# A latent-attention block on one core: GpSimd's rope goes ahead of the last unit's low half, and merged weights get two homes

### What is the reference?

```python
q  = rms_norm(xn @ wq_a.T, q_norm_w) @ wq_b.T        # 32 heads, 128 plain + 64 roped columns
kv = xn @ wkv_a.T                                    # 64 latent + 64 roped key columns, shared by the heads
kv_up = rms_norm(kv_c, kv_norm_w) @ wkv_b.T          # per head 128 key + 128 value columns
scores = (q_nope . k_nope + rope(q_pe) . rope(k_pe)) / sqrt(192), causal
s = softmax(scores) @ v  @ wo.T
g = silu(xn @ W_base.T + b_base + lora_out)          # 8 experts of rank 16, the best two weighted
```

### What does the change do?

Three things are moved. GpSimd's `rope` of unit u is now followed by the low half of unit u - 1; before, it was followed by the low half of u. In a step, the low part of the rope weights now comes behind the rope; before, it came first. The merges of an iteration, which were fillers at steps 29 and 30, are at 16 and 29. As the merge at 16 falls into the output projection that still reads the iteration before's merged weights, odd iterations keep theirs in space of the transposed input, which is no longer needed then.

```diff
-M_STEPS = [29, 30]
+M_STEPS = [16, 29]
...
+        def merged_slot(p):
+
+            high, low = (Mh2, Ml2) if p // GP % 2 else (Mh, Ml)
+            return high[:, p % GP, :], low[:, p % GP, :]
...
+        Mh2, Ml2 = xTh[:, 1:1 + GP, 0:D], xTl[:, 1:1 + GP, 0:D]
...
-                        mm = pe.matmul(dst[:, :], src[:, t % NQ * P:(t % NQ + 1) * P], (Mh, Ml)[b][:, j, :],
+                        mm = pe.matmul(dst[:, :], src[:, t % NQ * P:(t % NQ + 1) * P], merged_slot(GP * g + j)[b],
...
-                    act.activation(Mh[:, i % GP, :], src[:, :], ACT.Identity, scale=kvs[:, 0:1]).then_inc(s_hi, 1)
+                    act.activation(merged_slot(i)[0], src[:, :], ACT.Identity, scale=kvs[:, 0:1]).then_inc(s_hi, 1)
...
-                pool.wait_ge(s_ql, W(it, u, UPI))
-                if u % 4 == 1 and u > 4 and u // 4 + 1 < NP:
+                pool.wait_ge(s_ql, W(it, u - 1, UPI))
+                if u % 4 == 2 and u // 4 + 1 < NP:
                     pool.wait_ge(s_wr, W(it, u // 4 + 2, GP))
                 pool.wait_ge(s_sw[i], W(it, 32 * (u // AHEAD), 32 * UPI // AHEAD))
                 pool.tensor_tensor(q32[i][KL:P, :], q32[i][KL:P, :], CQ[KL:P, :], ALU.mult)
                 pool.tensor_tensor(qs[i][KL:P, :], qs[i][KL:P, :], SQ[KL:P, :], ALU.mult).then_inc(s_qv, 1)
                 pool.wait_ge(s_qv, W(it, u + 1, UPI))
                 pool.tensor_tensor(q32[i][KL:P, :], q32[i][KL:P, :], qs[i][KL:P, :], ALU.add).then_inc(s_qa, 1)
-                low_query(it, u)
+                pool.wait_ge(s_qa, W(it, u + 1, UPI))
+                low_query(it, u - 1)
...
             def step(it, k, s):
+                if k == 0 and s == 1:
+                    low_query(it, 2)
+                for kind, i in fillers(k, s - 1) if s else fillers(k - 1, SPI - 1) if k else ():
+                    if kind == "q":
+                        rope(it, i)
+                if k == NI - 1 and s == SPI - 12:
+                    low_query(it, NU - 1)
                 for kind, i in fillers(k, s):
                     if kind == "A":
                         rope_weights(it, i)
-                if k == 0 and s in (1, 4):
-                    low_query(it, 2 + s // 4)
-                for kind, i in fillers(k, s - 1) if s else fillers(k - 1, SPI - 1) if k else ():
-                    if kind == "q":
-                        rope(it, i)
...
-                    dve.scalar_tensor_tensor(out=Ml[:, i % GP, :], in0=src[:, :], scalar=kvs[:, 0:1],
-                                             in1=Mh[:, i % GP, :].bitcast(f32), op0=ALU.mult, op1=ALU.subtract)\
-                       .then_inc(s_drained, 1)
+                    high, low = merged_slot(i)
+                    dve.scalar_tensor_tensor(out=low, in0=src[:, :], scalar=kvs[:, 0:1], in1=high.bitcast(f32),
+                                             op0=ALU.mult, op1=ALU.subtract).then_inc(s_drained, 1)
```

### What does the profiler show before the change?

The page is one execution under the profiler, slowest core; times in us unless marked ns, Lnnn a source line. Parts: engine busy times, 40 slices in busy tenths (PEclk is TensorE's granted clock), DMA queues, the critical chain, the costliest instruction groups (busy, mean ns, idle before and its releaser), DMA issues. The chain is left out here.

```text
span 550.6 us, 10244 instructions
## 1 busy us (share of the span) xinstructions
PE 482.4 (88%) x3088; PEld 379.1 (69%) x3088; DVE 425.2 (77%) x1350; ACT 386.7 (70%) x1049; POOL 367.9 (67%) x316
## 2 busy tenths in 40 slices
PE   4878889988989897989898989898989998988493
PEld 3766767765768675868685768687867785866362
DVE  6987687578867886788788868787778787768756
ACT  3642386468867885788688868887788788777810
POOL 0646747357777776787688768876787788767164
PEclk9999999999979998899999998999799999998986
DMA  7640067447978688768896888688768867696653
GB/s 290 192 122 0 2 123 142 87 77 141 196 138 139 122 176 141 130 134 166 167 158 125 166 162 149 124 174 169 141 124 173 168 124 116 143 166 106 126 193 117
DMA packets 197701, 77.17 MB, mean 140 GB/s; under 512 B 172816, under 2 KB 189840, under 8 KB 197520
## 3 DMA queue, kind: packets, MB, share of 16 engines
q1 hardware_dynamic: 197216, 75.54, 68.2%
q10 hardware_dynamic: 432, 1.00, 0.5%
HBM read 24.60 MB, written 2.10 MB: 48 GB/s over the span
## 5 line engine op out<-in xcount | busy, mean ns | idle before, releaser
L1074 DVE SCALAR_TENSOR_TENSOR probsHL<-bank,rinv,probsHL 128x128 f16<-128x128 f32 (+3 forms) x256 | 139.8, 546 | 51.6 <-ACT probsHL L696 50.1
L696 ACT ACTIVATE probsHL<-bank,rinv 128x128 f16<-128x128 f32 (+3 forms) x256 | 135.0, 527 | 60.3 <-ACT bank L685 47.1
L830 POOL TENSOR_TENSOR ql<-q,qh 128x512 fp32r<-128x512 f32 x64 | 82.1, 1283 | 87.8 <-ACT qh L679 85.5
L1066 DVE CUSTOM_DVE_ANT_0 bank<-bank,mask 128x128 f32<-128x128 f32 (+3 forms) x256 | 125.5, 491 | 18.4 <-PE bank L520 18.3
L685 ACT ACTIVATE bank<-bank,nmax 128x128 f32<-128x128 f32 (+3 forms) x256 | 128.1, 500 | 9.6 <-DVE nmax L1066 9.1
L520 PE MATMUL bank<-kTh,qh 128*128 128x128 f32 (+3 forms) x256 | 94.8, 370 | 19.8 <-DVE probsHL L1074 19.0
L804 POOL TENSOR_TENSOR q<-q,CQ 64x512 f32<-64x512 f32 x60 | 76.8, 1280 | 30.0 <-DMA qs<-q 25.0
L520 PE MATMUL bank<-kTh,ql 128*128 128x128 f32 (+3 forms) x256 | 84.5, 330 | 0.0
L520 PE MATMUL bank<-kTl,qh 128*128 128x128 f32 (+3 forms) x256 | 84.5, 330 | 0.0
L520 PEld LDWEIGHTS bank<-kTh,qh 128*128 128x128 f32 x256 | 49.6, 194 | 50.5 <-POOL ql L830 18.1
L443 PE MATMUL bank<-R,QWh 128*128 128x512 f32 x192 | 67.6, 406 | 15.3 <-DVE Ml L976 12.0
(11 more groups left out here) (130 smaller groups left out, 905.7 us busy)
## 6 DMA issues: line engine op xcount, KB each, us to landing
Wbuf<-in_wp SPq DMA_DIRECT2D x64, 144.0 KB, 3.1
qs<-q SPq DMA_DIRECT2D x120, 64.0 KB, 2.6
Wbuf<-in_wp SPq DMA_DIRECT2D x64, 112.0 KB, 2.9
xin<-in_x SPq DMA_DIRECT2D x8, 256.0 KB, 4.7
probsT<-probsHL SPq DMA_TRANSPOSE x128, 4.0
Wbuf<-in_x SPq DMA_DIRECT2D x1, 2048.0 KB, 9.2
out<-acc SPq DMA_DIRECT2D x8, 256.0 KB, 2.0
Wbuf<-in_wb SPq DMA_DIRECT2D x1, 1024.0 KB, 8.7
```

Source lines behind the costliest of these rows:

```text
L696: act.activation(PN[n // 2 % 4][:, f:f + w], sBank[n % NS][:, 0:w], ACT.Identity, scale=rinv[:, n // 2 % 4, n % 2:n % 2 + 1]).then_inc(s_p ...
L830: pool.tensor_tensor(ql[u % 4][:, :], q32[u % AHEAD][:, :], qh[u % 4][:, :].bitcast(f32), ALU.subtract)\
L1066: dve.tensor_tensor_reduce(sBank[n % NS][:, 0:w], sBank[n % NS][:, 0:w], mask[:, S - w:S], 1.0, -MASKED, ALU.add, ALU.min, nmax[:, n % 8:n ...
L1074: dve.scalar_tensor_tensor(out=dst[:, f + w:f + 2 * w], in0=sBank[n % NS][:, 0:w], scalar=rinv[:, n // 2 % 4, n % 2:n % 2 + 1], in1=dst[:, ...
```

### How fast was the old version?

| what | value |
| --- | --- |
| median of 3 runs | 548.62 us (548.51 to 548.67) |
| profiled execution, its own time | 552.43 us |
| its span | 550.6 us |
| TensorE matmul (PE) busy | 482.4 us, 88% |
| VectorE (DVE) busy | 425.2 us, 77% |
| ScalarE (ACT) busy | 386.7 us, 70% |
| GpSimd (POOL) busy | 367.9 us, 67% |
| mean granted TensorE clock | 0.955 |

### What was predicted before the run?

The prediction took the kernel as bound by TensorE, with a query's chain close behind. It added 58 us for GpSimd's order less 10 us for the merges, giving 597 us, range 560 to 635.

### Did it help?

Slower: a run takes 9.8% more time than it did.

The changed kernel takes 601.67 us (median of 4 runs, 597.67 to 606.48) where the kernel before takes 548.57 us beside it: a ratio of 1.0979 with a 95% interval of 1.0887 to 1.1071, 53 us slower.

The account below looks back on a forecast made before the run.

Parts of the forecast that it names:

- The merges: Merges 13 steps apart, so step 31's query finds its bank drained: at most 18.3 us back, about 10 expected.
- the way from a query to the end of the low half behind its rope: Query matmul at 249.94 to low half's end at about 263.5: 13.6 us, where TensorE's order leaves 10.5.
- Swaps would land sooner once TensorE stalls: Other engines and DMA queue catch up during TensorE's stalls; an estimated 2 us less leaves 0.55 us a unit, 33 us.
- the way out that the prediction named: Early swaps let GpSimd's idle time, spent before on the high half, absorb the move; only merges count, ending at 540 us.
- The size of the order's cost: GpSimd's low half behind the next unit's rope ends 3.1 us after TensorE wants it; cost taken as 58 us.
- the two bounds: GpSimd order's cost over 60 units: 93 us at 1.55 us each, or 33 us at 0.55 with swaps sooner.
- the loop spans two units: The loop from query matmul to low half's end covers two units, so its overrun is about 1.55 us a unit.
- the prediction's rule: 13.6 us against 10.5 over a loop of two units: about 1.55 us overrun a unit, for 60 units.
- "At most": Upper limit on the merges' gain: TensorE's waits for a merge's low half, 12.0 + 6.3 = 18.3 us.
- Rope weights last: Adds some time, no size given: the queue's next weight load, ahead of a swap, waits for the rope weights.

### Why was the prediction right: the low half missed its deadline, and merges and clock each moved more than was reckoned?

- **The main cause.** The change made the kernel 53 us slower (548.57 to 601.67 us) because GpSimd makes the low half of a unit only after the rope of the next unit. That rope needs a query matmul that TensorE issues just six steps ahead of the scores that want the low half. With everything of the change but GpSimd's order, the kernel took 530.03 us; on top of that the order costs 71.6 us. With the low half's place changed alone, it took 605.83 us in its fastest run. In the changed kernel's trace TensorE stands 70.3 us before `scores`, 41 times, for a low half.
- **That it is the slack and not the order itself.** The prediction compared the way from a query to the end of the low half behind its rope, 13.6 us, with the 10.5 us that TensorE's order left from that query to the scores. With the query matmul two steps earlier and the new order kept, the kernel took 548.62 us, and with the same earlier query and the old order also 548.62 us: given two steps more, the order adds nothing that can be seen. The wait on the low half fell from 70.3 to 8.6 us. The earlier query itself costs 18.6 us beside the 530.03 us of the merges alone, and a small cost of the order could hide behind that.
- **Swaps would land sooner once TensorE stalls.** The prediction reckoned 2 us off the 13.6 us; in the changed kernel the way is 12.0 us in the median of 59 queries, 1.6 us off, as a rope starts 6.8 us after its query and no longer 8.7. That shortened the loop, but not enough, which is why the way out that the prediction named (GpSimd's idle time absorbs the move, 540 us) did not come about: GpSimd's 85.5 us of idle time for the high half became 165.7 us of idle time for the swapped copy.
- **The size of the order's cost.** It was put at 33 to 93 us and taken as 58; it was 71.6 us, or 1.19 us for each of 60 units. The 58 was a choice between the two bounds and not a sum. That the loop spans two units is borne out: from a query to the scores of the unit before, the mean went from 10.1 us with the merges alone to 12.5 us in the changed kernel, 2.4 us for two units. The sum priced waits alone. Between the profiled executions of the kernel with the merges alone and of the changed kernel (the fastest run of the one and the slowest of the other) the span grew by 604.7 - 526.1 = 78.6 us, of which 48.9 us is idle time of TensorE and 29.7 us is the same matmuls at a lower granted clock (0.974 and 0.92). This second term was missing. The waits alone, by the prediction's rule with the measured way, would be (12.0 - 10.5) / 2 us for each of 60 units, an estimate of 45 us.
- **The merges.** About 10 us was forecast, with 18.3 us of waits (12.0 + 6.3) as the most. Alone they gave 18.7 us (548.73 to 530.03). "At most" was wrong in kind: between the profiled executions, 24.5 us apart, TensorE lost 13.6 us of idle time and, as its clock went from 0.955 to 0.974, 10.9 us of busy time. The two errors, 13.6 us too little cost and 8.7 us too little gain, go against each other, so that the total of 597 us came out nearer than its terms. In that there is luck.
- **The terms do not add.** The prediction took a gain of the merges off a cost of the order. Taken in the other order the split is another one: the low half's late place alone costs 57.1 us (548.73 to 605.83 in its fastest run), close to the 58, and with the merges moved too (rope weights first, as there) the kernel takes 606.06 us, so that behind the late low half they give nothing. The trace of the late low half alone shows why: its queries have no wait for a merge left, where the kernel before lost 12.0 us to them.
- **Rope weights last.** The prediction let them add some, as the transfer queue waits for them. That step was wrong: the queue waits 2.2 us for them in the whole run, and with the rope weights put first again the kernel took 606.06 us, a ratio of 1.1093 (1.1048 to 1.1137) against 1.0979 (1.0887 to 1.1071). Whether weights last save a little is open, as the intervals overlap.
- **What stays open.** The cost of the late low half alone rests on one run, so that the split just given is good to a few us at best. Why the earlier query by itself costs 18.6 us was not tested; in its trace the output projections wait 13.1 us more.

### What carries over to other kernels?

When an in-order engine gets a long piece of work ahead of a short one, don't count its idle time; take the short one's reader, and count the steps from the new piece's first input to that reader. Here the order filled GpSimd's wait for the high half, but tied scores to a query only six steps older, 10.5 us for a way of 9.9 to 13.5 us. A change made of several parts should be timed in its parts, and their gains not simply added: here the merges alone gave 18.7 us, and behind the late low half nothing.

### What did the runs show of the hardware?

A wait of TensorE can cost more than its length. In the changed kernel it stood 2.34 us for a low half up to 274.87, and ran the next 3.5 us at a granted clock of 0.57, that is, mostly at the lower of its two levels, 1.2 and 2.4 GHz (columns: the stretch, its length, busy us of PE, PEld, DVE, ACT, POOL with their instructions, granted clock, DMA share, GB/s):

```profile
263.86:272.50 8.64, 8.64 (x66) 6.99 (x64) 6.44 (x24) 6.32 (x17) 4.18 (x4) 0.93 0.67 139
272.50:274.90 2.40, 0.06 (x3) 0.03 (x1) 1.43 (x6) 2.23 (x7) 2.15 (x2) 1.00 1.08 196
274.90:278.40 3.50, 3.50 (x12) 2.92 (x13) 1.43 (x4) 1.75 (x5) 1.75 (x2) 0.57 0.70 162
278.40:283.00 4.60, 4.60 (x26) 3.97 (x24) 3.80 (x11) 2.07 (x7) 3.37 (x3) 0.96 0.64 127
```

In that stretch a 128x512 matmul of the output projection shows 0.63 us; where the clock is back, 0.39 us. Not every wait does this. After the 2.94 us before 299.29 the clock was 0.51; after the 0.67 us before 290.59 and the 1.12 us before 315.68 it stayed at 1.00. The length of the wait alone does not decide it: after 2.21 us of waiting before 340.18 the clock was 0.52 in the next 3.5 us, after 2.19 us before 372.13 it was 1.00. Three of these stretches:

```profile
290.50:294.00 3.50, 3.41 (x18) 3.02 (x19) 2.78 (x10) 3.23 (x10) 0.73 (x2) 1.00 0.96 132
299.20:302.70 3.50, 3.41 (x20) 2.92 (x21) 1.92 (x7) 1.04 (x3) 2.56 (x3) 0.51 0.63 138
...
315.50:319.00 3.50, 3.32 (x27) 2.92 (x28) 2.63 (x10) 3.29 (x11) 0.12 (x1) 1.00 0.80 184
```

The Trainium skill, in "TensorE: Matmul & The Clock Gate", section "What's actually happening", says that "the default state is throttled, and activity releases the throttle"; the trace agrees in that the clock was 0.57 behind the wait of 2.34 us and 0.96 in the next stretch, after matmuls without a pause.
